# Half of one block expansion per chunk goes from GpSimd to VectorE in a gated delta-rule loop

**Profiler page.** How to read it: one execution, slowest core, us unless ns; L and a number is a source line. 1 busy time by engine, 2 the same in 40 slices (tenths; PEclk the granted TensorE clock), 3 DMA queues, 4 the chain that set the end, 5 groups by cost and what they waited for, 6 DMA issues and landing times.

```text
span 3032.7 us, 32895 instructions
## 1 busy us (share of the span) xinstructions
PE 2612.2 (86%) x11562; PEld 1529.2 (50%) x11562; DVE 1992.8 (66%) x2240; ACT 1292.0 (43%) x2048; POOL 1414.2 (47%) x712
## 2 busy tenths in 40 slices
PE   6999759958799999988369779968997889999998
PEld 2554524423488999865123233323332333577776
DVE  4667865556455666665389799788978877742223
ACT  3433125422124656433437556554755333243333
POOL 0222259911040000240199999798879888122221
PEclk9999779979899999999799989999998889999999
DMA  5443863252064667530155445545444446300000
GB/s 206 128 136 94 109 110 91 55 183 97 11 219 156 243 235 245 188 128 27 43 157 148 139 132 173 149 130 143 142 145 137 138 149 192 134 1 14 1 14 28
DMA packets 279780, 376.81 MB, mean 124 GB/s; under 512 B 126896, under 2 KB 148400, under 8 KB 274384
## 3 DMA queue, kind: packets, MB, share of 16 engines
q1 hardware_dynamic: 273936, 349.67, 38.9%
q0 software_dynamic: 5120, 16.78, 1.6%
q10 hardware_dynamic: 576, 8.39, 0.7%
HBM read 318.94 MB, written 67.37 MB: 127 GB/s over the span
## 4 chain that ended last, share of the span: by engine, by line
PE 59%; DVE 15%; issue 9%; POOL 8%; ACT 4%; DMA 3%; SPq 2%; DVEq 0%; POOLq 0%; ACTq 0%
PE psum L1793 9%; POOL arena L698 4%; PE psum L1918 4%; PE psum L1919 4%; PE psum L1739 3%; POOL arena L704 3%; PE psum L1830 2%; PE psum L1644 2%; PE psum L1646 2%; PE psum L1645 2%; PE psum L447 2%; PE psum L2514 2%; DVE arena L2298 2%; PE psum L1891 2%; DVE psum L1351 2%
## 5 line engine op out<-in xcount | busy, mean ns | idle before, releaser
L698 POOL TENSOR_TENSOR arena<-arena 128x1024 f32<-128x1024 f32 x256 | 638.1, 2506 | 229.4 <-PE psum L1793 118.4
L1793 PE MATMUL psum<-arena,cst 128*128 128x512 f32 x1024 | 528.1, 656 | 184.5 <-POOL arena L704 133.6
L938 ACT ACTIVATE psum<-arena,negA 128x512 f32<-128x512 f32 x512 | 333.4, 682 | 413.1 <-DVE arena L1351 366.3
L1793 PEld LDWEIGHTS psum<-arena,cst 128*128 128x128 f32 x1024 | 199.5, 206 | 498.7 <-issue 229.9
L1351 DVE TENSOR_TENSOR_SCAN psum<-psum,arena 128x512 f32<-128x512 f32 x256 | 298.9, 1213 | 87.0 <-POOL arena L698 86.1
L1351 DVE TENSOR_TENSOR_SCAN arena<-psum,arena 128x512 f32<-128x512 f32 x256 | 310.7, 1214 | 67.2 <-POOL arena L698 48.6
L704 POOL TENSOR_TENSOR arena<-arena 128x1024 f32<-128x1024 f32 x128 | 313.5, 2449 | 29.2 <-DVE arena L1351 29.1
L725 POOL TENSOR_TENSOR arena<-arena 128x512 f32<-128x512 f32 x64 | 94.2, 1472 | 330.7 <-ACT arena L1049 299.3
L1739 PE MATMUL psum<-arena 128*128 128x512 f32 x512 | 235.4, 604 | 7.7 <-DVE arena L1317 5.2
L671 POOL DMA_INDIRECT arena<-o_scr,r_ix x32 | 34.3, 1072 | 381.3 <-DMA o_scr<-arena 372.0
L2081 POOL TENSOR_TENSOR arena<-arena,cst 128x512 f32<-128x512 f32 x64 | 77.6, 1240 | 281.2 <-DVE arena L2380 193.4
(11 more groups left out here) (313 smaller groups left out, 5311.2 us busy)
## 6 DMA issues: line engine op xcount, KB each, us to landing
arena<-bc_scr SPq DMA_DIRECT2D x256, 512.0 KB, 5.3
arena<-w_exp SPq DMA_DIRECT2D x23, 1408.0 KB, 6.1
arena<-in_gu SPq DMA_DIRECT2D x48, 512.0 KB, 4.7
arena<-in_inw SPq DMA_DIRECT2D x32, 512.0 KB, 4.7
arena<-in_dn SPq DMA_DIRECT2D x31, 512.0 KB, 6.9
x_scr<-arena SPq DMA_DIRECT2D x23, 512.0 KB, 6.4
arena<-x_scr SPq DMA_DIRECT2D x23, 512.0 KB, 7.3
o_scr<-arena SPq DMA_DIRECT2D x23, 512.0 KB, 5.8
```

Of the source, the lines that this page charges most:

```text
L698: nc.gpsimd.tensor_tensor(dB[:, k % 4], du[:, j:j + 2], BC[:, k % RING, 0].unsqueeze(1).broadcast_to([P, 2, T]), ALU.mult).then_inc(s["db_ ...
L938: nc.scalar.activation(psum[:, bank], dt[:, b % 2, j + t], ACT.Exp, scale=negA2[:, at:at + 1]).then_inc(s["da_ok"], 1)
L1793: ins = mm(psum[:, t], ident, dB[:, k % 4, t], start=False, stop=(n == NS - 1))
```

**Timings so far.**

| what | value |
| --- | --- |
| median of 3 runs | 3034.48 us (3022.61 to 3035.3) |
| profiled execution | 3034.48 us, span 3032.7 us |
| the chunk loop in the trace | about 417 to 617 us |
| one half-step, where nothing else holds it up | 3.06 us (L2620 starts at 501.05 and 504.11) |
| 550 to 617 us: busy TensorE, VectorE, ScalarE, GpSimd | 66.70, 39.15, 31.25, 57.03 us of 67 |
| 550 to 617 us: expansions of GpSimd | 30 |
| whole span: busy TensorE, VectorE, ScalarE, GpSimd | 2612.2, 1992.8, 1292.0, 1414.2 us |

**Computes.**

```python
def step(S, inp):                                   # one token
    q_t, k_t, v_t, g_t, b_t = inp
    S = S * jnp.exp(g_t)[..., None, None]
    mem = jnp.einsum('bhk,bhkv->bhv', k_t, S)
    delta = (v_t - mem) * b_t[..., None]
    S = S + jnp.einsum('bhk,bhv->bhkv', k_t, delta)
    o_t = jnp.einsum('bhk,bhkv->bhv', q_t, S)
    return (S, o_t)
...
_, o = jax.lax.scan(step, S0, (qt, kt, vt, gt, bt))
```

**Modification.** GpSimd makes KX and QX as before, but TX only for the second group of heads (`TX[:, u, B:]`); all three of a chunk now wait together for `tr_mm` of the chunk two before. Chunk 1 is no longer prepared ahead of the wait for `t_in`. VectorE makes TX of the first group (`TX[:, u, 0:B]`), for chunk 0 ahead of the loop and for chunk i + 1 at the end of the half-step of group 1, chunk i, and signals `tx_ok`; TensorE waits for `tx_ok` or `tp_ok` by group. The first line only moves the count from which a later stage uses the same semaphore.

```diff
-                ("bt_mm", "qx_ok", NCH), ("bah_ok", "tx_ok", 0), ("bal_ok", "ax_ok", 2 * NCH), ("bd_mm", "ks_mm", 2 * NCH),
+                ("bt_mm", "qx_ok", NCH), ("bah_ok", "tx_ok", NCH), ("bal_ok", "ax_ok", 2 * NCH), ("bd_mm", "ks_mm", 2 * NCH),
...
             pool.wait_ge(s["k_out"], 32 * B)
-            for i in range(2):
-                expand(KX[:, i], KQ[:, 0], i, s["kx2_ok"])
-                expand(QX[:, i], QT, i, s["qx_ok"])
-            pool.wait_ge(s["t_in"], 16 * B)
-            for i in range(2):
-                expand(TX[:, i], MT, i, s["tp_ok"])
-            with pool.Fori(1, NCH // 2) as half:
+            with pool.Fori(0, NCH // 2) as half:
                 for u in range(2):
                     i = 2 * half + u
-                    pool.wait_ge(s["ks_mm"], 2 * i - 2)
+                    pool.wait_ge(s["tr_mm"], 2 * i + 2)
                     expand(KX[:, u], KQ[:, 0], i, s["kx2_ok"])
-                    pool.wait_ge(s["kst_mm"], 2 * i - 2)
                     expand(QX[:, u], QT, i, s["qx_ok"])
-                    pool.wait_ge(s["tr_mm"], 2 * i + 2)
-                    expand(TX[:, u], MT, i, s["tp_ok"])
+                    pool.wait_ge(s["t_in"], 16 * B)
+                    expand(TX[:, u, B:], MT[:, B:], i, s["tp_ok"])
...
                 v.memset(S[:, 1, hg * B:hg * B + B], 0.0).then_inc(s["dvx"], 1)
+            expand(TX[:, 0, 0:B], MT[:, 0:B], 0, s["tx_ok"])
+
             def chain_v(x, y, more=True):
...
                         v.tensor_tensor(S[:, w, ly], S[:, 1 - w, ly], gcp[:, ly, ds(k + 1, 1)].broadcast_to([P, B, DV]),
                                         ALU.mult).then_inc(s["dvx"], 1)
+                if x and hg == 1 and more:
+                    dve.wait_ge(s["tr_mm"], 4 + 2 * i - 1)
+                    expand(TX[:, 1 - u, 0:B], MT[:, 0:B], i + 1, s["tx_ok"])
...
-                    wait(pe, "tp_ok", i + 1)
+                    wait(pe, ("tx_ok", "tp_ok")[hg], i + 1)
```

**Estimate beforehand.** The prediction took TensorE, busy without gaps at 3.06 us a half-step, to set the loop's pace. A 1.8 us gain ahead of the loop and 1.6 us lost in it gave no change: 3034 us, range 3022 to 3044 us.

**After the run.** The edit cost 0.87% of the run time.

The changed kernel takes 3055.28 us (median of 4 runs, 3050.62 to 3060.0) beside 3034.89 us of the kernel before (median of 4), 20.4 us more. These two medians alone give a ratio of 1.0067. The ratio on record is 1.0087, with a 95% interval of 1.0066 to 1.0107: slower by 0.9%. It fits the larger sets of runs: 15 of the changed kernel (3050.62 to 3066.76 us, median 3059.19 us) and 25 of the kernel before (median 3032.53 us). By that ratio the change costs about 26 us (an estimate, 0.0087 of 3034.89 us).

The account below looks back on a forecast made before the run.

Parts of the forecast that it names:

- GpSimd doesn't set the pace: First attention layer's chunk loop: GpSimd waits 21.8 us for TensorE, so taking half of the TX expansion from it shortens nothing.
- its later, joint wait: GpSimd's later wait for KX and QX costs nothing: about 4.9 us of work has 6.1 us before the first operand is due.
- VectorE has room: VectorE's added 0.69 us expansion falls between state scaling and Vd, idle 0.58 us; Vd starts 0 to 0.1 us later.
- the loop's term: In the chunk loop, Vd's delay goes into the period: 32 chunks by 0.05 us, 1.6 us, at most about 3 us.
- The rival: VectorE has no room in the loop: 32 by 0.69 is 22 us, 3056 us; slower by over 0.5% had chance 0.09.
- VectorE's triangular inverse gets faster: Ahead of the loop, with two GpSimd expansions fewer, products over 576 and 676 elements take about 1.12 and 1.31 us: 1.8 us less.

**Why the prediction was wrong: it checked who the new work delays, and not when its result is due.**

The change moves half of the TX expansion from GpSimd to VectorE, and the forecast was 3034 us, no change. It took 3055.28 us beside 3034.89 (medians of 4 runs each), and by the ratio on record 0.87% more (0.66 to 1.07), about 26 us.

**The main cause.** A chunk of the loop has two half-steps, one for each group of heads. TensorE's first matmuls in the half-step of group 0 read TX, the very tile that VectorE now makes at the end of the half-step just before. VectorE can begin it only behind its state update, which waits for TensorE's last transpose, and the state scaling; it then ends at 516.96 us in the profile, and TensorE, which would have gone on at 515.90, starts at 517.01: 1.11 us late, once a chunk. The chunk went from 6.12 to 7.23 us. With the same expansion, of the same length, one half-step earlier the kernel took 3032.48 us beside 3032.53 us of the one before (ratio 0.999, 0.9973 to 1.0008) and a chunk 6.11 us.

**Right: GpSimd doesn't set the pace, so relieving it gains nothing.** With the new split kept, and VectorE's tile made half a chunk earlier, GpSimd's waits for TensorE from 420 to 620 us rose from 21.8 to 48.3 us, and the kernel took as long as before the change (3032.48 us beside 3032.53). **Right: its later, joint wait is free.** With GpSimd's new order alone, and all of its expansions, the kernel took 3028.59 us (ratio 0.9987, 0.9969 to 1.0004).

**Right as far as it went: VectorE has room.** The forecast put the expansion into an idle gap of 0.58 us ahead of VectorE's next operation, Vd, with a delay of 0 to 0.1 us. An expansion in exactly that place, into a tile that nothing reads, left the kernel at 3028.4 us (ratio 0.999, 0.9972 to 1.0007).

**The step that failed: the loop's term, 32 by 0.05 us, 1.6 us.** It counted only what the new work pushes back on its own engine, the next VectorE operation and the matmuls that need that. It never asked, in the loop, for the new result's own reader. The diff names it (`tx_ok` ahead of the first TX matmuls), and the trace before had the time. Around the start of a half-step of group 0 it shows (start us, us, instruction):

```profile
504.39 5.70 POOL L2069 TENSOR_TENSOR arena<-arena,cst 128x1024 f32<-128x1024 f32 x3 [0.80 <-PE psum L2615]
...
507.15 0.59 PE L2590 MATMUL psum<-cst 128*128 128x512 bf16 x2
...
507.67 0.43 PE L2611 MATMUL psum<-arena 128*32 128x128 f32 x8
...
507.85 0.29 DVE L2437 TENSOR_TENSOR tmpA<-tmpA,psum 128x128 f32<-128x128 f32 x1
```

The TX matmuls (L2611) start right behind the filler matmuls (L2590), 0.18 us before VectorE begins to scale the state (L2437). Work that stands behind this scaling can't be done in time: it would start at about 508.06 and end at about 508.75, 1.1 us after its reader could have begun (an estimate from these rows, with 0.69 us for the expansion and an overlap of 0.08 us with the scaling, as in the trace after). GpSimd had no such trouble: its three expansions, begun at 504.39, ended at 510.09, and the TX matmuls of group 0 that read the last of them started at 513.79, 3.7 us later.

**The rival came out near in time for the wrong reason.** It was 0.69 us by 32, 22 us, for a VectorE without room: 3056 us. Two runs refute it: with the expansion one half-step earlier, and with an unread one in its place, the kernel didn't get measurably slower than before (ratio 0.999 in both, with upper bounds of 1.0008 and 1.0007). That the forecast of the rival lies near the measured time is luck, as the loss is the balance of other terms.

**The balance.** The changed loop makes VectorE's new tile 31 times. 29 starts are 1.11 us late, 32.3 us. The last costs 1.0 us. The first costs 0.4 us, as TensorE waits for ScalarE there in both kernels. That makes 33.8 us. Before the change TensorE also waited in the loop for the keys that come back from memory, 8 times and 4.7 us, which made the loop 4.3 us longer. The trace after shows no such wait. 33.8 less 4.3 is 29.5 us, and the loop grew by 29.6. It began 3.5 us earlier, so it ended 26.1 us later, which is about what the ratio of 1.0087 gives for the kernel, 26 us. In the two traces the program ends only 21.8 us later: 4.3 us came back in later stages, which the change doesn't touch. That difference isn't explained; single runs of one kernel lie as far apart (the 25 of before from 3023.01 to 3043.94 us).

**Right, ahead of the loop: VectorE's triangular inverse gets faster, forecast at 1.8 us.** With two of GpSimd's four expansions gone, VectorE's products over 576 and 676 elements went from 2.05 and 2.15 us to 1.13 and 1.34 (1.12 and 1.31 were forecast): 1.7 us. With GpSimd's new order alone they also took 1.13 and 1.34. The other 1.9 us of the earlier start was there before these products, and no run explains it: the one over 324 elements began at 386.69 us before and at 384.79 after. The Trainium skill, SBUF — State Buffer, "Who interferes with whom", says that a VectorE instruction with two SBUF inputs contends with a GpSimd instruction that reads SBUF, and one with at most one SBUF input, outside the 2-port modes, doesn't. The trace agrees: those products read SBUF twice, while the loop's expansions, with their mask in PSUM, took 0.69 us on average beside a GpSimd that was busy 57.03 of 67 us, and as long, 0.69 us, beside the relieved one, busy 43.66 of 67.

**What to carry to other kernels.**

When work moves to another engine, ask two questions of the trace: what the new work pushes back on its engine, and when its result is due beside the earliest time the new producer can have it. An engine with idle time isn't enough; the slot must lie ahead of the reader, and behind an in-order queue the earliest time is set by what the operations ahead of it wait for. Here the same expansion of 0.68 us cost 1.11 us a chunk in one slot and nothing in the slot one half-step earlier, which the double buffer already allowed.

**What the runs showed that wasn't expected.**

The wait that VectorE's expansion ended was longer than the expansion: 1.11 us for 0.68 us of work, as the two state operations ahead of it (515.64 to 516.36 us), which had been off TensorE's path to the TX matmuls, became part of that path.

And VectorE filled 0.58 us of idle time with an expansion of 0.68 us, with no delay of what followed (Vd 3.06 us apart with and without it). An instruction that follows another at once starts a little before that one's recorded end. In the run with the expansion one half-step earlier, the scaling (509.38, 0.29 us long) ends at 509.67 and the expansion starts at 509.59; that ends at 510.27 and Vd starts at 510.25. The two overlaps, 0.08 and 0.02 us, are the 0.10 us that were missing.
